# Two decoder layers on one core: another sequence of stages on every engine

**Trace summary.** One profiled execution on the slowest core, in us unless ns is written; L12 is line 12 of the kernel. 1 busy time (PEld: TensorE's weight loads), 2 busy tenths in 40 slices (PEclk: granted clock), 3 DMA queues, 4 the chain that ended last, 5 costly groups with the idle time before them and its releaser, 6 DMA issues. The chain is left out here.

```text
span 3363.5 us, 90349 instructions
## 1 busy us (share of the span) xinstructions
PE 3043.3 (90%) x26647; PEld 2630.4 (78%) x26648; DVE 2622.8 (78%) x7542; ACT 2253.0 (67%) x8327; POOL 747.2 (22%) x1002
## 2 busy tenths in 40 slices
PE   6699999999999999999997788888888888599998
PEld 4588888888888888888886677777777777487998
DVE  5688888888888888888884577777777777787776
ACT  4477777777777777777774677777777777243333
POOL 0122222222222222222221111111111111033333
PEclk8799999999999999999999899999999999699999
DMA  5111111111111111111110000000000000023443
GB/s 202 36 42 42 45 52 41 41 41 42 44 52 41 41 41 42 44 52 41 41 42 14 22 20 23 19 19 22 21 19 23 19 19 19 10 104 117 135 139 88
DMA packets 128164, 161.51 MB, mean 48 GB/s; under 512 B 35027, under 2 KB 92000, under 8 KB 126560
## 3 DMA queue, kind: packets, MB, share of 16 engines
q1 hardware_dynamic: 117456, 126.94, 12.8%
q0 software_dynamic: 10640, 33.71, 2.6%
HBM read 102.60 MB, written 61.53 MB: 49 GB/s over the span
## 5 line engine op out<-in xcount | busy, mean ns | idle before, releaser
L644 ACT ACTIVATE work<-bank,att 128x128 f32<-128x128 f32 x2048 | 720.5, 377 | 75.9 <-DVE att L634 70.0
L644 ACT ACTIVATION_READ_ACCUMULATOR work<-bank,att 128x1 f32 x2048 | 445.6, 218 | 0.0
L291 POOL TENSOR_TENSOR tiny<-tiny,const 128x1 f32<-128x1 f32 x384 | 214.8, 559 | 1001.9 <-DVE tiny L309 991.9
L634 DVE TENSOR_REDUCE att<-bank 128x4 f32<-128x512 f32 x512 | 335.1, 686 | 126.5 <-PE bank L627 126.3
L1149 DVE SCALAR_TENSOR_TENSOR work<-work,small 128x127 f32<-128x127 f32 (+2 forms) x1152 | 317.4, 345 | 75.1 <-ACT work L975 70.6
L627 PEld LDWEIGHTS bank<-work 32*128 32x128 f32 x4096 | 257.0, 191 | 123.8 <-issue 94.0
L663 PE MATMUL bank<-const,work 128*128 128x128 f32 x2048 | 321.4, 280 | 22.6 <-ACT work L644 18.4
L627 PE MATMUL bank<-work 32*128 32x128 f32 x4096 | 306.7, 289 | 37.9 <-ACT work L1733 26.0
L663 PEld LDWEIGHTS bank<-const,work 128*128 128x128 f32 x2048 | 237.5, 142 | 76.1 <-ACT work L644 38.7
L177 PE MATMUL bank<-w1r,workr 128*128 (+2 forms) x802 | 267.7, 334 | 0.3 <-issue 0.2
L177 PE MATMUL bank<-w0r,workr 128*128 128x256 f32 (+1 forms) x640 | 215.7, 337 | 36.2 <-DVE workr L1129 33.3
(11 more groups left out here) (321 smaller groups left out, 8086.0 us busy)
## 6 DMA issues: line engine op xcount, KB each, us to landing
work<-decay_sums SPq DMA_DIRECT2D x128, 256.0 KB, 3.3
work<-pair_rows SPq DMA_DIRECT2D x91, 258.0 KB, 2.7
pair_rows<-extra SPq DMA_DIRECT2D x128, 182.0 KB
work<-in_ctx SPq DMA_DIRECT2D x128, 128.0 KB, 2.0
x_res<-in_x POOLq DMA_DIRECT2D x8, 1024.0 KB, 14.1
recurrence_out<-r_xo_ SPq DMA_DIRECT2D x64, 128.0 KB, 1.7
work<-recurrence_out SPq DMA_DIRECT2D x64, 128.0 KB, 2.0
work<-in_experts SPq DMA_DIRECT2D x64, 60.0 KB, 1.9
```

What stands on the lines that cost most here:

```text
L291: e.tensor_tensor(y_, x_, const[:, C_ROOT:C_ROOT + 1], ALU.pow).then_inc(S[pre + "_rs"], 1)
L634: e.tensor_reduce(a_nm[:, 4 * g:4 * g + 4], sc_banks[g % 2][:, :].rearrange("p (h k) -> p h k", k=P), AX.X, ALU.max, negate=True).then_inc ...
L644: last = e.activation(Pb[g % 2][:, c * P:c * P + P], sc_banks[g % 2][:, c * P:c * P + P], ACT.Exp, bias=a_nm[:, 4 * g + c:4 * g + c + 1], ...
```

**Timings so far.**

- time, median of 3: 3358.44 us
- the profiled execution: 3365.25 us, its span 3363.5 us
- PE busy: 3043.3 us (90%), 26647 matmuls
- DVE busy: 2622.8 us (78%)
- ACT busy: 2253.0 us (67%)
- POOL busy: 747.2 us (22%)
- mean granted TensorE clock: 0.962

**Computes.**

```
x = x + L0_attn(norm(x))            # state-space mixer: projection, convolution, decay-weighted mixing, gate, out projection
x = x + L0_xattn(norm(x), ctx_1024) # 16 heads: q from x, k and v from ctx, rotary, softmax, out projection
x = x + L0_ffn(norm(x))             # gated recurrence: the state of tile b comes from tile b - 1
x = x + L1_attn(norm(x))            # 16 heads, 4 key/value heads
x = x + L1_xattn(norm(x), ctx_1024) # one head of 256
x = x + L1_ffn(norm(x))             # 8 experts, two for each token, and a shared one
```

**Change tried.** The number of steps written out beside the loop follows the largest lag (tensor in layer 0: 6 to 5, sync 4 to 7, gpsimd 5 to 3; layer 1: vector 7 to 6, gpsimd 13 to 5, sync 3 to 4), and three pieces of work done once sit at other steps (`late_high` after step 1 for 2, `late_diagonal` after step 0 for 1, `early_choice` from step NB + 2 for NB + 3). As an example of the diff, TensorE in layer 1:

```diff
@@ -1647,61 +1661,55 @@
                 def step(i):
                     b = i - 2
                     if live(b):
+                        att1["turn"](e, b, 0)
                         att1["scores"](e, b, 1)
-                    b = i - 1
-                    if live(b):
-                        s_transpose(b)
+                        att1["turn"](e, b, 1)
                     b = i - 3
                     if live(b):
                         s_out(b)
-                    b = i - 2
-                    if live(b):
-                        att1["turn"](e, b, 1)
                     b = i - 1
                     if live(b):
                         s_project(b)
+                    b = i - 6
+                    if live(b):
+                        g_transpose(b)
                     b = i - 2
                     if live(b):
                         att1["turn"](e, b, 2)
-                    b = i - 6
-                    if live(b):
-                        g_transpose(b)
-                    b = i - 2
-                    if live(b):
                         att1["turn"](e, b, 3)
                     b = i - 4
                     if live(b):
                         d_scores(b)
+                    b = i - 6
+                    if live(b):
+                        g_logits(b)
                     b = i - 2
                     if live(b):
                         att1["values"](e, b)
-                    b = i - 6
-                    if live(b):
-                        g_logits(b)
+                    b = i - 4
+                    if live(b):
+                        d_turn(b)
                     b = i - 1
                     if live(b):
                         s_turn_qk(b)
+                    b = i - 3
+                    if live(b):
+                        d_transpose(b)
+                    b = i - 2
+                    if live(b):
+                        att1["turn_inverse"](e, b)
                     b = i - 4
                     if live(b):
-                        d_turn(b)
-                    b = i - 2
-                    if live(b):
-                        att1["turn_inverse"](e, b)
-                    b = i - 3
-                    if live(b):
-                        d_transpose(b)
+                        d_values(b)
                     b = i - 1
                     if live(b):
                         att1["scores"](e, b, 0)
-                    b = i - 4
-                    if live(b):
-                        d_values(b)
+                    b = i
+                    if live(b):
+                        s_transpose(b)
                     b = i - 3
                     if live(b):
                         d_project(b)
-                    b = i - 1
-                    if live(b):
-                        att1["turn"](e, b, 0)
 
                 pipeline(e, 6, step)
```

More of the change, by code:

```diff
@@ L942, in step @@
                         att0["turn"](e, b, 1)
+                    b = i - 5
+                    if live(b):
+                        r_candidate_out(b)
                     b = i - 1
@@ L945, in step @@
                         m_tokens(b)
-                pipeline(e, 6, step)
+                    b = i - 3
+                    if live(b):
+                        att0["turn"](e, b, 2)
+                    b = i - 2
+                    if live(b):
+                        c_transpose(b)
+                    b = i - 3
+                    if live(b):
+                        att0["turn"](e, b, 3)
+                    b = i - 1
+                    if live(b):
+                        m_mix(b, 0)
+                    b = i - 3
+                    if live(b):
+                        att0["turn_inverse"](e, b)
+                    b = i - 1
+                    if live(b):
+                        m_mix(b, 1)
+                    b = i - 2
+                    if live(b):
+                        c_project(b)
+                    b = i
+                    if live(b):
+                        m_transpose(b)
+                    b = i - 1
+                    if live(b):
+                        m_turn(b)
+                    b = i - 4
+                    if live(b):
+                        r_transpose(b)
+                    b = i - 3
+                    if live(b):
+                        att0["values"](e, b)
+                pipeline(e, 5, step)
             @block.scalar
@@ L1105, in step @@
                         m_tokens(b)
+                    b = i - 3
+                    if live(b):
+                        att0["take"](e, b, 2)
+                    b = i - 1
+                    if live(b):
+                        m_exp(b, 1)
                     b = i - 2
                     if live(b):
-                        c_context(b)
                         hi("c", b, c_T[:, 0, 0:2], bank[3][:, 0:D].rearrange("p (k t) -> p k t", k=2), "c_kv")
@@ L1111, in step @@
                     if live(b):
-                        att0["take"](e, b, 2)
-                        att0["exponents"](e, b, 3)
+                        att0["take"](e, b, 3)
+                    b = i - 5
+                    if live(b):
+                        r_candidate(b)
+                    b = i - 3
+                    if live(b):
+                        att0["take_inverse"](e, b)
+                    b = i - 1
+                    if live(b):
+                        m_yhi(b)
+                        m_square(b)
+                    b = i
+                    if live(b):
+                        take_T("m_tr", b, m_xT, bank[0][:, 0:D].rearrange("p (k t) -> p k t", k=2), "m_xnT",
+                               "m_xbc", "m_z")
+                    b = i - 4
+                    if live(b):
+                        take_T("r_tr", b, r_T, bank[7][:, 0:D].rearrange("p (k t) -> p k t", k=2), "r_xnT", "r_go")
+                    b = i - 2
+                    if live(b):
+                        c_heads(b)
+                    b = i - 1
+                    if live(b):
+                        c_context(b)
+                    b = i - 2
+                    if live(b):
+                        c_values(b)
+                    b = i - 3
+                    if live(b):
+                        c_ohi(b)
+                    b = i
+                    if live(b):
+                        m_taps(b)
+                        m_exp(b, 0)
+                    b = i - 2
+                    if live(b):
+                        att0["exponents"](e, b, 0)
+                        att0["exponents"](e, b, 1)
+                    b = i
+                    if live(b):
+                        m_gate(b)
+                    b = i - 4
+                    if live(b):
+                        r_gates(b)
+                    b = i - 2
+                    if live(b):
+                        att0["take"](e, b, 0)
+                    b = i
+                    if live(b):
+                        m_silu(b)
                 def late_high():
@@ L1292, in step @@
                     if live(b):
-                        att0["maximum"](e, b, 3)
+                        att0["maximum"](e, b, 1)
+                    b = i - 1
+                    if live(b):
+                        m_convolve(b)
+                    b = i - 3
+                    if live(b):
+                        att0["maximum"](e, b, 2)
+                        att0["maximum"](e, b, 3)
+                    b = i - 1
+                    if live(b):
+                        m_silu(b)
+                        m_gate(b)
+                    b = i - 4
+                    if live(b):
+                        c_residual(b)
+                        row_statistics(e, "r", b, x_res[:, ds(b * D, D)], r_cols, ("c_x2", b + 1))
                     b = i - 1
@@ L1310, in step @@
                         m_weights(b, 1)
-                        m_gate(b)
+                    b = i - 2
+                    if live(b):
+                        lo("c_", b, c_T[:, 1, 0:2], bank[3][:, 0:D].rearrange("p (k t) -> p k t", k=2), c_T[:, 0, 0:2])
                     b = i
@@ L1333, in step @@
                         r_update(b)
+                    b = i
+                    if live(b):
+                        m_relative(b, 0)
+                    b = i - 1
+                    if live(b):
+                        m_root(b)
+                        m_residual(b)
+                    b = i - 3
+                    if live(b):
+                        att0["normalise"](e, b, c_o_)
+                    b = i - 1
+                    if live(b):
+                        row_statistics(e, "c", b, x_res[:, ds(b * D, D)], c_cols, ("m_x1", b + 1))
+                    b = i
+                    if live(b):
+                        m_relative(b, 1)
                 def late_diagonal():
@@ L1393, in step @@
                 def step(i):
-                    b = i - 5
+                    b = i - 1
+                    if live(b):
+                        inverse_root(e, "c", b, *c_cols[2:])
```

(96 more changed lines are left out.)

182 lines of the change are left out of this document (38 added, 144 removed).

**Effect.** About level: a run takes 0.33% more time than it did.

The changed kernel takes 3371.31 us (median of six runs, 3368.45 to 3373.17) against 3359.87 us for the kernel before, run beside it: a ratio of 1.0033, 95% interval 1.0020 to 1.0046. It is slower by 11.4 us, where some 50 us less had been forecast. The profiled execution took 3368.45 us with a span of 3366.7 us, the shortest of the six.

What follows compares the result with a forecast made beforehand. The prediction took TensorE's in-order queue to bound both layers. Savings of 20 us in layer 0 and 38 us in layer 1 made 58 us, shaded to 50, giving 3308 us, range 3245 to 3368.

Steps and rivals of the forecast that it cites:

- The bound: Both layers: TensorE's in-order queue sets the time; only its waits can change, some 4% of layer 0, 13% of layer 1.
- The wait of c_out: Layer 0: attention output's low part moves ahead of VectorE's long convolution, so 0.54 us a tile of TensorE waiting should go.
- What layer 0 gives back: Layer 0, TensorE: stages no longer separating turn2 from turn3 and m_turn from m_out cost 0.2 us; net gain 20 us.
- Layer 1: Waits before scores, values and s_turn_qk, 1.35 us a tile together, shrink by 0.6 us a tile, saving 38 us.
- Filling and draining: Loop starts and ends: shorter filling and draining is worth about nothing against the unrolled steps.
- The strongest way to the other side: Both layers: later maxima delay exponential chains 0.5 us a tile beyond savings, 64 us; 3390 us; slower by over 0.2%: 0.17.
- VectorE's wait for GpSimd's root behind s_join: Layer 1: VectorE now waits for GpSimd's root right behind s_join; for this the 58 us saving was shaded to 50.

**Why the prediction was wrong.**

**The main cause.** The change made the kernel slower by 11.4 us because the new order costs 50 us in layer 0 and saves 39 us in layer 1. Of the 50 us, about 40 come from one stage: in layer 0 GpSimd's addition of a bias row (add_bias) now follows directly on its sine product (rotate), and so runs at the same time as VectorE's cosine product, which waits for the same sine product. That stretches the cosine product from 0.69 to 1.21 us, in all 51 tiles between 300 and 1700 us. Its result goes through one sum into the transposes of q and k (c_turn_qk), for which TensorE waits. Moving add_bias alone to an earlier place in the changed kernel brought it to 3335.6 us, 28 us below the kernel before (3363.8 us beside it), with the product at 0.69 us again; moving add_bias alone behind rotate in the kernel before brought that from 3363.8 to 3402.5 us, with the product at 1.21 us.

The Trainium skill, page "SBUF — State Buffer", section "Who interferes with whom", says that a VectorE instruction with two inputs in SBUF and a GpSimd instruction that reads SBUF exclude each other, and that the one that comes second waits for the first. The cosine product has two SBUF inputs, and add_bias reads SBUF and starts 0.07 us earlier; in direction the trace agrees, and nearly in size: by an estimate from the trace, a full exclusion would make the product last the 0.67 us that add_bias still has to run and its own 0.69, 1.36 us together, and it lasts 1.21 us.

**The bound.** The prediction said that TensorE's in-order queue sets the time in both layers and that only its waits could change. That held in layer 0, at a clock of 1.00 before and after. In layer 1 it missed the clock: the granted clock there was 0.95 before, from 2050 to 2900 us, and the prediction gave its return no term.

**The wait of c_out.** The prediction said that the low part of the attention output, moved ahead of the convolution on VectorE, would take 0.54 us a tile of waiting away. It did: the 20.5 us before c_out in 1000 us are gone.

**What layer 0 gives back.** This is the step that failed. The prediction put "0.2 us given back" a tile, because on TensorE one stage of the recurrence (r_candidate_out) no longer stands between the transposes (turn) of the last two score groups, and m_transpose no longer between m_turn and m_out; with that it had 20 us gained in layer 0. It lost 50 us. The traces show 1.88 us of named waits in a tile after against 0.96 us before. In one tile after, those are c_turn_qk 0.61 us, the turn of group 3 0.56, m_mix 0.28, scores 0.25 and m_out 0.18. In one before, they are c_out 0.55, c_turn_qk 0.29 and 0.12 before m_tokens. The distance of two tiles rose by 0.87 us, from 26.55 to 27.42, instead of falling by 0.3. The prediction had named the bank that the turns share, and the direction was right, but 0.56 us alone is more than the 0.2 us that it gave back in all. It had named the wait before c_turn_qk (10.8 us in 1000 us) and then never asked what GpSimd's new order does to the product behind it; it took durations from the rows as fixed, when two engines that run at once changed them. With add_bias moved away the layer is at 26.80 us a tile, 0.25 above the kernel before: that is the rest, about 10 of the 50 us (50.3 less 39.7; the loops fill faster, which takes back a part of 64 times 0.25 us). Which of the four other waits makes it is open. Putting r_candidate_out back between the turns, with c_transpose ahead of both, removes 0.84 us of them and makes the kernel 6 us slower than the changed one (3381.6 us), since the mixer's m_tokens then waits 1.1 us a tile for VectorE's m_silu. In the new order m_silu begins 0.76 us later behind c_turn_qk, 0.55 us of it because the convolution ahead of it begins later.

**Layer 1.** The prediction put 0.6 us a tile, 38 us. The total was close (with layer 1 alone in the new order the kernel took 38.9 us less, 3324.9 against 3363.8 us), but mostly by luck. At full clock a tile takes 0.32 us less, 14.97 instead of 15.29, about half of what was forecast, some 18 us over the 56 distances of the steady part. The holes before the values and before s_turn_qk shrank as said (in 700 us from 17.3 to 1.7 and from 19.4 to 10.6 us), but d_project got one of 16.0 us and that before s_project grew from 8.5 to 18.5 us. The named waits explain 0.21 of the 0.32 us (76.5 us over 44 tiles before, 71.7 over 47 after); the rest has no name in the trace. The larger part is the granted clock, for which the prediction had no term. Before, in each of four places three of four tiles in a row take 18.34, 16.71 and 16.71 us, together 5.9 us over their 15.29, and in a fifth place one takes 18.34: 4 x 5.9 + 3.05 = 26.6 us. (18 + 26.6 is more than the 41.9 us between first and last tile, since the last four distances, where the loops run empty, are together 2.9 us longer after.) After, there is none, with PE's busy share unchanged at 89 to 90% of the stretch from 1950 to 2800 us. With the old order of layer 1 the mean clock of that stretch is 0.97, with the new order 1.00, whatever layer 0 ran before it. Why the old order falls to 1.2 GHz there and the new one does not is not settled: the tiles just ahead of the falls take the same 15.29 us, with the same stages, as those elsewhere in the layer. A longer single pause of TensorE is not the reason: its longest gap in the stretches ahead of the falls is 0.44 us, and in the new order, which keeps the full clock from 2000 to 2800 us, it is 0.50 us. All gaps of a tile together are longer in the old order, 1.75 against 1.54 us; whether that is the reason no run tests.

**Filling and draining.** The prediction put the shorter filling and draining at about nothing. The first four distances of layer 0 are together 8.2 us shorter, its first tile starts 4.7 us later, and the last four distances of layer 1 are 2.9 us longer: 0.6 us less in all, as was said.

**The strongest way to the other side.** The prediction gave 3390 us for a longer chain through the maxima and the exponentials. The end was slower, but in layer 0 the cause was another. VectorE's wait for GpSimd's root behind s_join came as said (0.67 us a tile in layer 1), and layer 1 became faster all the same. What that wait costs no run isolates; the wait before s_project, further down the same chain, grew by 0.2 us a tile.

**What to carry to other kernels.**

When a schedule is changed, check every pair of VectorE and GpSimd instructions that can now run at the same time, before counting waits: a duration read from a trace holds only for the neighbours that it had there. When one instruction follows a producer in the producer's own queue and another engine's instruction waits for that producer's semaphore, the two start together (here 0.07 us apart); if one is on the path of the bounding engine and the other is not, put something between them, or move the one that nobody waits for. A stage that looks misplaced may be the cover of another engine's wait, as TensorE's r_candidate_out was for the wait for VectorE's m_silu, so undo parts of a reordering one at a time and in the company they came with.

**What the runs showed of the hardware that was not expected.**

GpSimd's one-column power (line 291, 0.55 us, which reads SBUF too) also runs at the same time as the cosine product in the kernel before, and does not stretch it: the product takes 0.69 us beside it (691 to 694 ns in 53 of 53 tiles). GpSimd and then VectorE in one tile of the kernel before:

```profile
1006.28 1.31 POOL L1384 TENSOR_TENSOR work<-work,const 128x512 f32<-128x512 f32 x1 [4.75 <-DVE work L1221]
1007.55 0.55 POOL L291 TENSOR_TENSOR tiny<-tiny,const 128x1 f32<-128x1 f32 x1
```

```profile
1007.62 0.69 DVE L1225 TENSOR_TENSOR work<-work,const 128x512 f32<-128x512 f32 x1 [0.56 <-POOL work L1384]
```

So, as far as GpSimd's times in a profile can be trusted to a tenth of a microsecond, an overlap alone is not enough; the wide addition (128 by 256, 0.73 us) delays it and the one-column power does not. The Trainium skill, page "SBUF — State Buffer", section "SBUF: two separate sides", says that whichever of the two starts first holds the ports that they share for the whole of its instruction, and that the other is blocked. For the power and the cosine product the measurement differs, and it decides here.

Both sides pay. In the changed kernel GpSimd's second token scaling (line 1380) takes 1.58 us against 1.05 before, and VectorE's copy of 26 columns (line 1145) beside it 0.68 against 0.18 us. With add_bias moved to the earlier place they stay as long (1.58 and 0.68 us), so they are no part of the 40 us; whether they are a part of the other 10 us of layer 0 is not shown. And with add_bias behind rotate in the kernel before, the one-column power that follows add_bias takes 1.00 us instead of 0.55.
